# Last stage of a graph network kernel: the experts' third bias as a 65th row of their weights, and the last chunk's router among the fourth chunk's additions

## The diff under test

The third biases of the four experts become row 64 of the tile that holds their third weights (now `w_and_b_expert_3`, 65 rows), and `eh2` gets a row 64 that holds ones, set once at the start of the stage by DVE. PE waits for that (`s_row`) ahead of its first product. The product of `moe_down` is then over 65 rows and holds the bias, and the 20 scalar_tensor_tensor of each chunk go. What is left of the helper, the shared bias, is `add_shared_bias`, and it now stands right behind the second norm of its chunk, which it waits for. In the loop of c = 4 the norm of chunk 4 follows its mlp at once; `route(4)` stands between the additions of expert 0 and of expert 1 of chunk 3. On ACT both exponentials of chunk 4 move ahead, to behind the read of expert 2's second layer of chunk 3.

```diff
-        self.e3, self.e3_b = core.sb(ctx, "w_expert_3", [P // 2, NE, F]), core.sb(ctx, "b_expert_3", [P, NE, F])
+        self.e3 = core.sb(ctx, "w_and_b_expert_3", [P // 2 + 1, NE, F])
...
-            bring(self.e3_b[:, :, :], a["L1_ffn_eb3"].partition_broadcast(P))
+            bring(self.e3[P // 2:P // 2 + 1, :, :], a["L1_ffn_eb3"].unsqueeze(0))
...
-        eh2 = arena[0:P // 2, at_eh2:at_eh2 + NE * TN].rearrange("p (e n) -> p e n", n=TN)
+        eh2 = arena[0:P // 2 + 1, at_eh2:at_eh2 + NE * TN].rearrange("p (e n) -> p e n", n=TN)
...
-        def add_expert_biases(dve, c):
-
-            for e in range(NE):
-                for j in range(TC):
-                    node = X[:, c * TC + j, :]
-                    if e:
-                        dve.wait_ge(s_eb, (c * NE + e - 1) * TC + j + 1)
-                    nc.vector.scalar_tensor_tensor(out=node, in0=tw.e3_b[:, e, :], scalar=wf[:, c % 2, j, e:e + 1], in1=node,
-                                                   op0=ALU.mult, op1=ALU.add).then_inc(s_eb, 1)
-            dve.wait_ge(s_eb, (c + 1) * NE * TC)
+        def add_shared_bias(dve, c):
+
+            dve.wait_ge(s_norm[1], (c + 1) * TC)
             nodes = X[:, chunk(c), :]
             nc.vector.tensor_tensor(nodes, nodes, tw.s3_b[:, :].unsqueeze(1).to_broadcast([P, TC, F]), ALU.add).then_inc(s_sb, 1)
...
                 pe.wait_ge(tw.sem, tw.count)
+                pe.wait_ge(s_row, 1)
                 project(pe, 0)
...
-                for n, (net, l) in enumerate(MOE_UPS):
+                            if n == len(MOE_UPS) - 2 and c == LAST_C:
+                                exp_gates(act, LAST_C)
+                                exp_pair(act, LAST_C)
+                for net, l in MOE_UPS:
                     read_moe(act, LAST_C, net, l)
-                    if n == 2:
-                        exp_gates(act, LAST_C)
-                    if n == 4:
-                        exp_pair(act, LAST_C)
...
                 dve.wait_ge(s_iota, 1)
+                nc.vector.memset(eh2[P // 2:P // 2 + 1, :, :], 1.0).then_inc(s_row, 1)
                 link(nc.vector.memset(L[:, :, NE:EL], -1e30))
...
                     if c:
                         norm(dve, 2, c - 1)
+                        add_shared_bias(dve, c - 1)
...
                     finish_mlp(dve, c)
-                    if c:
-                        add_expert_biases(dve, c - 1)
                     if c == LAST_C:
                         norm(dve, 2, LAST_C)
-                    if c:
-                        finish_moe(dve, c - 1)
-                route(dve, link, LAST_C)
-                add_expert_biases(dve, LAST_C)
-                finish_moe(dve, LAST_C)
+                        add_shared_bias(dve, LAST_C)
+                        finish_moe(dve, LAST_C - 1, ["s", 0])
+                        route(dve, link, LAST_C)
+                        finish_moe(dve, LAST_C - 1, range(1, NE))
+                    elif c:
+                        finish_moe(dve, c - 1, ["s"] + list(range(NE)))
+                finish_moe(dve, LAST_C, ["s"] + list(range(NE)))
```

More of the change, by code:

```diff
@@ L2201, in load @@
                 bring(self.e2[:, e, :], a["L1_ffn_eW2"][e])
-                bring(self.e3[:, e, :], a["L1_ffn_eW3"][e])
+                bring(self.e3[0:P // 2, e, :], a["L1_ffn_eW3"][e])
             bring(self.e1_b[:, :], a["L1_ffn_eb1"].rearrange("e p -> p e"))
             bring(self.e2_b[:, :], a["L1_ffn_eb2"].rearrange("e p -> p e"))
-            bring(self.e3_b[:, :, :], a["L1_ffn_eb3"].partition_broadcast(P))
+            bring(self.e3[P // 2:P // 2 + 1, :, :], a["L1_ffn_eb3"].unsqueeze(0))
 MLP = 4 * F // P
@@ L2282, in stage_tail @@
         misc = core.ps(ctx, "flip", [P, 2, 512])
-        (s_up, s_act, s_down, s_read, s_flip, s_turn, s_lg, s_logit, s_tb, s_feat, s_b2, s_eb, s_sb, s_dve, s_e1, s_e2, s_iota,
+        (s_up, s_act, s_down, s_read, s_flip, s_turn, s_lg, s_logit, s_tb, s_feat, s_b2, s_sb, s_dve, s_e1, s_e2, s_iota,
          s_out) = (core.sem(n) for n in (
              "up_made", "hidden_made", "down_made", "down_read", "flipped", "turned", "logits_raw", "logits_read",
-             "bias_p_added", "features_added", "bias_2_added", "expert_biases_added", "shared_bias_added", "dve", "exp_1", "exp_2",
+             "bias_p_added", "features_added", "bias_2_added", "shared_bias_added", "dve", "exp_1", "exp_2",
              "iota", "stored"))
+        s_row = core.sem("row_of_ones")
         s_t = [core.sem(f"features_in_{i}") for i in range(SLOTS)]
@@ L2432, in read_moe @@
                     else:
-                        to, b = (eh1[:, net, half(h)], tw.e1_b[:, net:net + 1]) if l == 1 else (eh2[:, net, half(h)],
+                        to, b = (eh1[:, net, half(h)], tw.e1_b[:, net:net + 1]) if l == 1 else (eh2[0:P // 2, net, half(h)],
                                                                                              tw.e2_b[:, net:net + 1])
@@ L2533, in route, with finish_moe @@
             link(nc.vector.tensor_tensor(wf[:, c % 2, :, :], hot[:, 0, :, :], hot[:, 1, :, :], ALU.add))
-        def add_expert_biases(dve, c):
-            for e in range(NE):
-                for j in range(TC):
-                    node = X[:, c * TC + j, :]
-                    if e:
-                        dve.wait_ge(s_eb, (c * NE + e - 1) * TC + j + 1)
-                    nc.vector.scalar_tensor_tensor(out=node, in0=tw.e3_b[:, e, :], scalar=wf[:, c % 2, j, e:e + 1], in1=node,
-                                                   op0=ALU.mult, op1=ALU.add).then_inc(s_eb, 1)
-            dve.wait_ge(s_eb, (c + 1) * NE * TC)
+        def add_shared_bias(dve, c):
+            dve.wait_ge(s_norm[1], (c + 1) * TC)
             nodes = X[:, chunk(c), :]
             nc.vector.tensor_tensor(nodes, nodes, tw.s3_b[:, :].unsqueeze(1).to_broadcast([P, TC, F]), ALU.add).then_inc(s_sb, 1)
-        def finish_moe(dve, c):
-            dve.wait_ge(s_sb, c + 1)
-            for net in ["s"] + list(range(NE)):
+        def finish_moe(dve, c, nets):
+            if "s" in nets:
+                dve.wait_ge(s_sb, c + 1)
+            for net in nets:
                 for j in range(TC):
```

## What the kernel has to compute

```python
def _L1_ffn_ref(x, sW1, sb1, sW2, sb2, sW3, sb3, eW1, eb1, eW2, eb2, eW3, eb3, gW, gb):
    E, TOPK = (4, 2)
    def _experts_mlp(x, eW1, eb1, eW2, eb2, eW3, eb3):
        h = jax.nn.relu(jnp.einsum('baf,efh->ebah', x, eW1) + eb1[:, None, None, :])   # 256 -> 128
        h = jax.nn.relu(jnp.einsum('ebah,ehg->ebag', h, eW2) + eb2[:, None, None, :])  # 128 -> 64
        o = jnp.einsum('ebag,ego->ebao', h, eW3) + eb3[:, None, None, :]               # 64 -> 256
        return jnp.moveaxis(o, 0, -1)
    all_out = _experts_mlp(x, eW1, eb1, eW2, eb2, eW3, eb3)
    shared = _shared_mlp(x, sW1, sb1, sW2, sb2, sW3, sb3)      # 256 -> 256 -> 128 -> 256
    gates = jax.nn.softmax(x @ gW + gb, axis=-1)
    topv, topi = jax.lax.top_k(gates, TOPK)
    topw = jax.nn.softmax(topv, axis=-1)
    sel = jnp.take_along_axis(all_out, topi[:, :, None, :], axis=-1)
    return shared + jnp.sum(sel * topw[:, :, None, :], axis=-1)
...
x = x + _L1_ffn_ref(_layernorm(x, axis=-1)[None], ...)[0]
```

## Baseline

| | |
|---|---|
| median of 3 runs | 3679.51 us (3667.97 to 3680.68) |
| the profiled execution | 3674.5 us, of which its span is 3672.7 us |
| granted TensorE clock, mean | 0.934 of full |
| PE busy | 83% of the span |
| DVE busy | 78% |
| ACT busy | 60% |
| moe of chunk 1 on PE | 3424.47 to 3456.24 us of the span |
| same for chunk 0 | 3346.21 to 3378.07 |
| last `down` of moe of chunk 4 | ends 3665.65 |

### One profiled run, no edit

How to read it: one execution, slowest core, us unless ns; L and a number is a source line. 1 busy time by engine, 2 the same in 40 slices (tenths; PEclk the granted TensorE clock), 3 DMA queues, 4 the chain that set the end, 5 groups by cost and what they waited for, 6 DMA issues and landing times. The chain is left out here.

```text
span 3672.7 us, 45213 instructions
## 1 busy us (share of the span) xinstructions
PE 3043.4 (83%) x15824; PEld 1562.9 (43%) x15826; DVE 2850.6 (78%) x3424; ACT 2209.2 (60%) x3171; POOL 350.1 (10%) x490
## 2 busy tenths in 40 slices
PE   3216766888888888899669969999999999969987
PEld 2212333333333333688547643333333333357765
DVE  8887987799999998455454459999999999934554
ACT  3101467899999998111123348889888888824332
POOL 0000000001111112000034400010111111000000
PEclk8557998999999999999879989999999999989998
DMA  2000234444443443444232154333333333210000
GB/s 55 0 0 23 78 145 156 125 117 117 113 117 108 117 113 90 177 144 151 76 114 65 57 194 112 88 88 89 90 89 88 89 89 89 69 62 22 8 8 14
DMA packets 191828, 325.64 MB, mean 89 GB/s; under 512 B 33388, under 2 KB 137046, under 8 KB 191632
## 3 DMA queue, kind: packets, MB, share of 16 engines
q1 hardware_dynamic: 175408, 294.36, 26.7%
q0 software_dynamic: 16224, 28.69, 2.8%
HBM read 254.53 MB, written 61.88 MB: 86 GB/s over the span
## 5 line engine op out<-in xcount | busy, mean ns | idle before, releaser
L921 PE MATMUL acc<-weights_then_messages,messages 128*64 128x400 f32 x3200 | 608.3, 513 | 93.7 <-DVE weights_then_messages L995 66.3
L2006 PE MATMUL acc<-weights,keys_and_values 128*64 128x400 f32 x3200 | 631.9, 516 | 2.4 <-DVE weights L2138 1.2
L2135 DVE SCALAR_TENSOR_TENSOR weights<-x,counts 128x1600 f32<-128x1600 f32 x304 | 555.0, 1826 | 18.0 <-ACT x L2102 7.6
L995 DVE SCALAR_TENSOR_TENSOR weights_then_messages<-rho,kappa,counts 128x800 f32<-128x800 f32 x400 | 415.0, 1082 | 4.8 <-PE acc L921 4.4
L2099 ACT ACTIVATE x<-scores 128x800 f32<-128x800 f32 x496 | 408.7, 851 | 13.5 <-PE scores L1993 13.4
L921 PEld LDWEIGHTS acc<-weights_then_messages,messages 128*64 128x64 f32 x3200 | 206.9, 137 | 491.7 <-issue 210.1
L1993 PE MATMUL scores<-q,keys_and_values 32*128 32x400 f32 x3200 | 386.5, 552 | 32.6 <-ACT x L2097 31.8
L943 ACT ACTIVATE weights_then_messages<-rho,wx 128x800 f32<-128x800 f32 x400 | 361.9, 953 | 26.0 <-DVE weights_then_messages L1000 17.2
L1000 DVE TENSOR_TENSOR weights_then_messages<-weights_then_messages,counts 128x1600 f32<-128x1600 f32 x200 | 365.0, 1825 | 5.4 <-ACT weights_then_messages L948 5.4
L2006 PEld LDWEIGHTS acc<-weights,keys_and_values 128*64 128x64 f32 x3200 | 195.1, 136 | 389.5 <-issue 347.9
L948 ACT ACTIVATE weights_then_messages<-weights_then_messages,kappa 128x800 f32<-128x800 f32 x400 | 360.5, 950 | 0.0
(11 more groups left out here) (371 smaller groups left out, 3642.6 us busy)
## 6 DMA issues: line engine op xcount, KB each, us to landing
counts<-edge_counts SPq DMA_DIRECT2D x200, 400.0 KB, 3.2
counts<-edge_counts SPq DMA_DIRECT2D x400, 200.0 KB, 2.4
edge_counts<-counts_out SPq DMA_DIRECT2D x40, 1000.0 KB, 4.1
counts<-edge_counts SPq DMA_DIRECT2D x24, 1600.0 KB, 7.1
w_first<-in_L_ffn_W_dram SPq DMA_DIRECT2D x8, 512.0 KB, 9.4
w_second<-in_L_ffn_W_dram SPq DMA_DIRECT2D x8, 512.0 KB, 8.8
y<-sums POOLq DMA_DIRECT2D x32, 100.0 KB, 2.7
denominators<-sums_of_weights POOLq DMA_DIRECT2D x32, 100.0 KB, 4.0
```

What stands on the lines that cost most here:

```text
L921: ins = nc.tensor.matmul(acc[64 * o:64 * o + 64, p, h, 0:CH], msg[:, t, r % 2 * Q + q, :], w[:, T % WR, q, half(h)], start=(t == 0), stop= ...
L995: nc.vector.scalar_tensor_tensor(out=w[:, T % WR, q, :], in0=rho[:, r % 2, q, :], scalar=kap[:, t, j:j + 1], in1=cbuf[:, T % CR, :], op0=A ...
L2006: ins = nc.tensor.matmul(acc[64 * e:64 * e + 64, p, 0:CH], msg[:, t, r % KF * 2 + p, D * e:D * e + 2 * D], w[:, U % WR, 2 * p + e, :], sta ...
L2135: ins = nc.vector.scalar_tensor_tensor(out=w[:, U % WR, :, :], in0=out, scalar=EXP_HI, in1=counts, op0=ALU.min, op1=ALU.mult)
```

## Expected

PE was taken to bound the last stage, DVE counting only where PE waits for it. Terms -12.6 - 13.4 + 4.8 + 0 + 1.3 - 1.7 = -21.6 us gave 3652.9 or 3657.9, taken as 3655; range 3645 to 3667.

## On the chip

New time over old: 0.994, so faster.

The changed kernel takes **3654.15 us** (median of 7 runs, 3648.67 to 3661.11), the kernel before 3678.22 (7 runs beside it): a ratio of 0.994, 95% interval 0.9925 to 0.9956. That is 24 us less. The forecast was 3655, from a sum of 21.6 less. The profiled execution took 3654.21 us, its span is 3652.4.

A forecast was written before the change was run, and what follows sets the result against it.

The forecast's parts named there:

- Norm of chunk 4: At the start of chunk 3's moe, the norm right behind mlp shrinks PE's wait from 9.57 to 0.13: 12.6 us gained.
- Rival (e): At chunk 3's moe start, the norm was not late by biases alone; half the first gain goes, -15 us; chance 0.06.
- Chunk 4's pass: The last moe pass falls from 45.15 us to the 31.77 of chunk 1's undisturbed pass: 13.4 us gained.
- The new wait: In chunk 3's pass, PE waits 4.8 us more at the second expert `down`, behind chunk 4's moved router.
- Rival (c): Rest of chunk 3 becomes bound by DVE, PE loses 6.6 us over the 15 additions: -15, some 3662; chance 0.06.
- The clock around it: One fall of the granted clock, at chunk 4's logits or the wait behind them, priced as before: 0 net.
- rival (a): Two clock falls, at chunk 4's logits and the new wait, and the late start at its bound: -17.1, some 3660; chance 0.20.
- Rival (b): No clock fall at chunk 4's logits or the new wait, and the memset hidden: -26.1, some 3651; chance 0.15.
- The row of ones: At the stage's start, DVE's memset of 2560 elements takes 2.19 us and delays PE's projection: 1.3 us more.
- 65 rows: In the experts' `down`, the row itself costs 0; nine changes of the array's shape at 0.19 go: 1.7 us gained.
- rival (d): 65-row `down` takes up to double in 20 groups; at double the kernel is 25 us slower, some 3702; chance 0.03.
- At nothing: Biases gone in chunks 0 to 2, shared bias behind the norm, one-row load in the attention: no gain or cost.

The follow-up runs named there:

- exponentials two reads earlier: The changed kernel with both of chunk 4's exponentials two reads earlier on ACT, behind expert 1's second read: 3642.57 us, ratio 0.9913 to the kernel before.
- bias row alone: The changed kernel with chunk 4's router and exponentials put back where they were before, bias row and early norm kept: 3645.48 us, ratio 0.992 to the kernel before.
- product over 128 rows: The changed kernel with the experts' third product over 128 rows, zeros behind row 64: 3653.49 us, ratio 0.9939 to the kernel before.
- router alone: The kernel before with chunk 4's router and exponentials moved as in the change, biases still on DVE: 3673.69 us, ratio 1.0 to the kernel before.
- exponentials one read earlier: The changed kernel with both of chunk 4's exponentials one read earlier on ACT, behind expert 3's first-layer read: 3655.98 us, ratio 0.9949 to the kernel before.
- row of ones by POOL: Against exponentials two reads earlier: POOL sets the ones, PE waits for them only at the first expert's third product; 3647.56 us, ratio 0.9924 to the kernel before.

## Review

### Why the prediction was right, point by point

- **What bounds the kernel** held. Both waits of the earlier trace rows ended where the chain said, and taking away what stood ahead of them took them away. Of the signs named, two came out otherwise: chunk 4's pass takes 33.05 us instead of 31 to 32, and the stage's first `down` starts 3.3 us later, counted from iota, instead of 2.7.
- **Norm of chunk 4**: 12.4 for 12.6. Rival (e) is out.
- **Chunk 4's pass**: 12.1 for 13.6 with its share of the shape changes. The missing 1.5 is the tail end of the half clock (13.44 for 11.99); in the kernel with the exponentials two reads earlier the whole 13.6 is there.
- **The new wait**: 4.8 for 4.8. The chain behind it is the counted one, table load, exponential, 3.6 us of router, one addition. Rival (c) is out, since the 15 additions do not hold PE up again: it works without a gap at half clock behind the wait.
- **The clock around it** is the step that was mis-sized. I took one fall at the price of the one before, net 0. In the profile the logits of chunk 4 lost nothing this time (2.13), so before's 3.2 us came back, but the fall at the wait cost 34.80 - 4.83 = 29.97 us for a pass that takes 23.38 undisturbed (bias row alone, 3579.89 to 3603.27), that is 6.6, and 1.45 more in the next pass: 8.0 us, net about +5. My price came from a fall whose slow stretch was 7 us long; behind this one came two and a half groups of 65-row `down` and one 64-column layer, and it stayed slow for 16. By the profiled stage (15.3 less) the kernel is thus nearer to rival (a)'s 17.1 than to the forecast, but not by its mechanism: (a) had falls at chunk 4's logits and at the wait, at 3.2 each. Rival (b), no fall, is out for the profiled execution. A second fall, unforeseen, stands at the logits of chunk 3: 3.14 and 19.96 us in the changed kernel where bias row alone has 2.37 and 17.39.

```profile
3541.96 3.14 PE flip L2337 x20
3545.10 19.96 PE down L2405 x80
```

  It is in all three profiles of the changed kernel; one of the kernel before, at mlp of chunk 1, is gone in them (7.17 us for 32 records instead of 8.86). The two weigh +3.3 and -1.7, which with 1.1 from the shape changes makes the table's +0.5.
- **The row of ones**: the memset takes 2.19 us as worked out from the earlier trace rows, and the one-partition form costs what the rows of 128 partitions give, and what one of 64x2560 takes (2.19, product over 128 rows). DVE begins it 0.8 us behind iota, which the forecast left out. The Trainium skill ("VectorE: DVE Perf Modes", Zero memsets) has one cycle per element, at 0.96 GHz 2.7 us by estimate; the trace has 2.19, that is 0.83 ns an element behind 59 ns at the front. The stretch it delays grew by 0.7 instead of 1.3, and the runs do not tie even that to it.
- **65 rows**: right on both counts. Ten records over 65 rows take 2.36, as over 128 (2.36) and 64 (2.35), so rival (d) is out; and the twelve products behind them take 3.38 instead of 3.57 in every pass. The profile prints the shape as 65*128. The six changes ahead of chunk 3's pass show as 1.14 us: 309.35 us from mlp's first product to chunk 4's last addition with the bias row alone, which has as many falls there as the kernel before with its 310.49. The Trainium skill ("TensorEngine Tiling (Array Packing)", Key Properties) says that a change of tiling mode drains the array; in this trace such a change cost 0.19 us.
- **At nothing**: the passes of chunks 0 to 2 are as long as before but for the shape changes (31.58 us for 31.77). In one reading the forecast was wrong, without effect on the sum: DVE does wait for a DMA in the attention, 8.5 us for `denominators_spread` near its end, but that is not a load of weights.

So the time came out as forecast, but not the sum: the profiled stage gained 15.3 us where 21.6 was worked out, the clock being the difference, and the medians moved by 22 to 24. That the median lies within 1 us of 3655 is thus in part luck. What closes the gap is not shown. The three kernels with the long half clock whose timed runs can be set against the kernel before (changed, router alone, exponentials one read earlier) come out 2 to 9 us faster in the medians than their tails say, those without it (bias row alone, two reads earlier) within 3; that would fit a shorter half clock in the other executions, but their mean granted clock does not settle it: the profiled execution of the changed kernel has 0.932 and the six beside it 0.932 to 0.938, in its second set 0.933 and 0.931 to 0.935. It may also be chance, as iota lies anywhere between 3229.4 and 3236.9 us in the ten profiles.

The larger lesson is in the two halves. The forecast costed the change as a whole and did not ask what each half is worth once the other is done. With the bias row in place, the router's old place costs 1.4 us of waiting; the move replaced that by 4.8 us and 8 us of half clock. Two rows of the forecast's own material would have told it: PE's stop at 13.7 us into chunk 4's pass, and the router's end at 14.6.

### What to carry to other kernels

When a change does two things, work out what the second is worth after the first, on the same timeline: here one half made the other's wait nearly vanish, and the second half then cost more than it brought. A step that is moved takes its place in every engine's list, and the place on the engine that only helps (ACT's exponential, two reads too late) set a wait on the one that matters; a wait of 3.6 us on PE was worth about as much as one of 4.8, because most of the price was the clock behind it. Where a wait on PE is long enough for the clock to fall, price it as its length plus the work behind it at half clock, and look what that work is.

### What the runs showed of the hardware

- The granted clock fell in waits of 4.8 us of PE that stand behind the logits, and 0.1 us behind one of 3.6; a wait of 1.4 in chunk 4's pass left it at 2.4 GHz. With 65-row and 64-row products behind the wait it stayed at 1.2 GHz for 16 to 17 us of uninterrupted work, in five profiles of three kernels (20 records of `down` in 8.83 us); with the same products over 128 rows, half of them zeros, it was back at 2.4 GHz after 5 us (4.95). PE's work before the clock rose differed in the rows alone (and DVE had two more us of memset at the start of the stage); the padding was tried at this one place.
- In the profiles the places of the falls repeat with the program: three profiles of the changed kernel have the same ones, to 0.1 us of tail, while edits elsewhere moved them to other products (the row of ones by POOL to those behind the logits of chunk 4, the router alone to the logits of chunk 2).
- Setting 2560 float32 elements on one partition takes DVE 2.19 us, and on 64 partitions as long.
